# A graph layer feeding a routed expert layer: 32 instead of 44 idle products, moved ahead of a branch, and the last graph block handled in another order

### What does this kernel compute?

```python
def _rgcn_layer(x, W, self_w, b, src, dst, edge_type, num_nodes):
    xW = jnp.einsum('ni,rio->rno', x, W)                 # 2500 x 256, 8 relations
    msg = xW[edge_type, src]
    agg = jax.ops.segment_sum(msg, dst, num_segments=num_nodes)
    return agg + x @ self_w + b

def _L0_ffn_ref(h, gate_w, gate_b, w1, b1, w2, b2):
    ...
    idx = jnp.argmax(probs, axis=-1)
    prb = jnp.take_along_axis(probs, idx[:, None], axis=1)[:, 0]
    one_hot = jax.nn.one_hot(idx, E, dtype=jnp.float32)
    pos = (jnp.cumsum(one_hot, axis=0) * one_hot).sum(-1).astype(jnp.int32) - 1
    kept = pos < C
    pos_safe = jnp.where(kept, pos, C)
    buf = jnp.zeros((E, C, D), dtype=h.dtype).at[idx, pos_safe].set(x, mode='drop')
    hmid = jax.nn.relu(jnp.einsum('ecd,edf->ecf', buf, w1) + b1[:, None, :])
    ybuf = jnp.einsum('ecf,efd->ecd', hmid, w2) + b2[:, None, :]
    ...

x = x + gnn(_layernorm(x))       # two _rgcn_layer calls with a relu between
x = x + ffn(_layernorm(x))
```

### Which lines change?

On TensorE, the idle products behind the branch go, and 32 of them stand ahead of it, directly behind the products that count the tokens before. Block 18's turn and gate products move from in front of block 19's weight steps to amid them (behind steps 8 and 12 of 0 to 15). On VectorE the last chunk is added before block 18 is added to x, so both last blocks come behind the last chunk. On ScalarE the copy of block 18's turned rows and the store of its x move behind the chunk loop; both stores of x then come after the routing of the last batch.

```diff
-WHILE_CHOOSING, WHILE_LOADING = 14, 44
+WHILE_CHOOSING, WHILE_LOADING = 14, 32
...
 # ScalarE
             def route(j, nth=0):
                 for k in range(*BATCHES[j]):
-                    if nth or k == NK - 1:
+                    if nth or k >= NK - 2:
                         take_x(k, nth)
...
-                    for b in range(NK - 1) if l == 1 else ():
+                    for b in range(NK - 2) if l == 1 else ():
                         if u == added_after(b) + 1:
                             send_rows(b)
...
-                    for k in range(NK - 1) if l == 1 else ():
+                    for k in range(NK - 2) if l == 1 else ():
                         if u == gated_after(k):
                             take_x(k)
...
                 if l == 1:
                     route(LATE_BATCH)
-                    send_rows(NK - 1)
+                    for b in range(NK - 2, NK):
+                        send_rows(b)
...
 # TensorE
-                    for k in range(NK - 1) if l == 1 else ():
+                    for k in range(NK - 2) if l == 1 else ():
                         if c == gated_after(k):
                             turn_x(k)
...
-                if l == 1:
-                    gate(NK - 2)
                 for w in range(W_STEPS):
                     weight_step(S, l, NK - 1, w)
+                    if l == 1 and w == W_STEPS // 2:
+                        turn_x(NK - 2)
+                    if l == 1 and w == W_STEPS - 4:
+                        gate(NK - 2)
                 if l == 1:
                     route(LATE_BATCH)
+                    keep_busy(WHILE_LOADING)
 
                 passes = passes_of(pe)
                 with pe.If(passes > 1):
...
-            keep_busy(WHILE_LOADING)
...
 # VectorE
                     if l == 1:
-                        for b in range(NK - 1):
+                        for b in range(NK - 2):
                             if c == added_after(b):
                                 add_block(S, b)
...
                 if l == 1:
-                    add_block(S, NK - 1)
+                    for b in range(NK - 2, NK):
+                        add_block(S, b)
                     route_all(LATE_BATCH)
```

More of the change, by code:

```diff
@@ L139, in turned_until @@
 def turned_until(chunk):
-    return (sum(turn_after(b) <= chunk for b in range(NK)), sum(gated_after(k) <= chunk for k in range(NK - 1)))
+    return (sum(turn_after(b) <= chunk for b in range(NK)), sum(gated_after(k) <= chunk for k in range(NK - 2)))
 def normalised_after(k):
```

### What did one profiled run look like?

How to read it: one execution, slowest core, us unless ns; L and a number is a source line. 1 busy time by engine, 2 the same in 40 slices (tenths; PEclk the granted TensorE clock), 3 DMA queues, 4 the chain that set the end, 5 groups by cost and what they waited for, 6 DMA issues and landing times.

```text
span 1017.2 us, 23539 instructions
## 1 busy us (share of the span) xinstructions
PE 888.4 (87%) x5312; PEld 773.2 (76%) x5312; DVE 587.8 (58%) x1725; ACT 220.4 (22%) x325; POOL 644.0 (63%) x687
## 2 busy tenths in 40 slices
PE   1498897998998989699899899999999979999994
PEld 1386686886867877677678788878877769999994
DVE  6744364554544554244466565557655633799996
ACT  4011111111111111101121111112111113567562
POOL 3577777777777777277777777777777760022133
PEclk9989899998997999989899999999999998999997
DMA  8434546444446444133534434434334332554640
GB/s 257 131 113 130 177 118 192 118 116 146 120 137 208 119 147 118 55 109 115 145 107 121 148 115 149 116 117 118 116 117 116 114 131 78 177 169 134 198 126 24
DMA packets 75578, 133.85 MB, mean 132 GB/s; under 512 B 19164, under 2 KB 50937, under 8 KB 75431
## 3 DMA queue, kind: packets, MB, share of 16 engines
q0 software_dynamic: 32320, 84.73, 28.4%
q1 hardware_dynamic: 35084, 40.89, 12.8%
q10 hardware_dynamic: 8027, 6.66, 2.1%
HBM read 113.10 MB, written 22.60 MB: 133 GB/s over the span
## 4 chain that ended last, share of the span: by engine, by line
PE 45%; POOL 25%; issue 13%; DMA 9%; DVE 4%; DVEq 1%; ACTq 1%; ACT 0%; SPq 0%; POOLq 0%
POOL ring L528 25%; PE bank L859 13%; PE bank L893 12%; DMA ring<-table,src_rows 8%; PE bank L1044 5%; PE bank L1045 4%; PE bank L1046 4%; PE bank L880 2%; PE bank L939 1%; DVE accum L1256 1%; DMA rows<-in_x 1%; ACTq L707 1%; PE bank L1068 1%; DVE rows L1166 1%; PE bank L882 1%
## 5 line engine op out<-in xcount | busy, mean ns | idle before, releaser
L528 POOL DMA_INDIRECT ring<-table,src_rows x608 | 578.2, 951 | 208.5 <-issue 195.7
L859 PEld LDWEIGHTS bank<-hot,ring 128*128 128x128 f32 x2432 | 352.5, 199 | 147.1 <-DMA ring<-table,src_rows 105.2
L859 PE MATMUL bank<-hot,ring 128*128 128x112 f32 x2432 | 391.4, 290 | 72.7 <-DMA ring<-table,src_rows 55.6
L1256 DVE TENSOR_TENSOR accum<-bank,accum 128x224 f32 x626 | 245.2, 392 | 350.9 <-PE bank L859 333.4
L893 PE MATMUL bank<-weights,accum 128*128 128x256 f32 x1280 | 382.2, 396 | 0.7 <-DVE accum L1256 0.7
L893 PEld LDWEIGHTS bank<-weights,accum 128*128 128x128 f32 x1280 | 209.7, 198 | 7.4 <-DVE accum L1256 0.9
L1252 DVE TENSOR_SCALAR hot<-key_iota,key 128x112 f32<-128x112 f32 x626 | 182.7, 294 | 0.0
L579 POOL DMA_INDIRECT out<-y_out,slot_info x32 | 36.2, 1131 | 137.9 <-DVE y_out L1460 130.9
L643 ACT ACTIVATE turned_rows<-bank 128x256 f32<-128x256 f32 x40 | 15.3, 383 | 412.0 <-PE bank L871 394.5
L661 ACT ACTIVATE accum<-empty_rows 128x2048 f32<-128x2048 f32 x37 | 70.8, 1913 | 87.0 <-PE bank L893 48.0
L1044 PE MATMUL bank<-slot_hi,w_hi 128*128 128x392 f32 x128 | 43.8, 342 | 1.3 <-DVE slot_lo L1466 1.3
(11 more groups left out here) (175 smaller groups left out, 665.4 us busy)
## 6 DMA issues: line engine op xcount, KB each, us to landing
until_experts<-table SPq DMA_DIRECT2D x1280, 1.0 KB
until_experts<-table ACTq DMA_DIRECT2D x1024, 1.0 KB
w_raw<-in_L_ffn_w SPq DMA_DIRECT2D x16, 1024.0 KB, 5.8
ring<-table,src_rows POOLq DMA_INDIRECT x608
dispatched<-empty_rows SPq DMA_DIRECT2D x16, 393.5 KB
weights<-in_L_gnn_W SPq DMA_DIRECT2D x4, 1024.0 KB, 7.5
slot_rows<-dispatched SPq DMA_DIRECT2D x8, 392.0 KB
slot_res<-dispatched SPq DMA_DIRECT2D x8, 392.0 KB
```

Of the source, the lines that this page charges most:

```text
L528: pool.indirect_dma_start(ring[:, q, :], None, table[l], bass.IndirectOffsetOnAxis(ap=src_rows[:, c:c + 1], axis=0),).then_inc(L[l]["slot" ...
L859: last = nc.tensor.matmul(chunk_sum[c % SUMS][:, h, :], rows_in[:, h * 128:(h + 1) * 128], hot[:, c % HOTS, :], start=True, stop=True)
L1256: return V.tensor_tensor(at, chunk_sum[u % SUMS].rearrange("c h (r n) -> c h r n", r=R), at, ALU.add)
```

### How long did it take before?

| | before |
|---|---|
| median of 3 runs | 1018.09 us (1016.75 to 1020.52) |
| the profiled execution's own time | 1019.01 us |
| its span in the trace | 1017.2 us |
| TensorE busy | 888.4 us (87%) |
| VectorE busy | 587.8 us (58%) |
| ScalarE busy | 220.4 us (22%) |
| GpSimd busy | 644.0 us (63%) |
| mean granted TensorE clock | 0.955 of full speed |

### Did it help?

About level: a run takes 0.21% less time than it did.

| | before | changed |
|---|---|---|
| median of 20 runs | 1018.06 us (1016.41 to 1021.28) | 1016.53 us (1014.11 to 1017.86) |
| ratio to before, 95% interval | | 0.9979 (0.9971 to 0.9987) |
| span of the profiled execution | 1017.2 us | 1013.3 us |

The change makes the kernel 0.21% faster: by the ratio 2.1 us of 1018, between 1.3 and 3.0 by its interval (the two medians alone lie 1.5 us apart). The two spans differ by 3.9 us, which is more.

What follows compares the result with a forecast made beforehand. It took a chain from the last chunk to the first expert, then a full TensorE, as the bound. Gains of 5.2 and 0.7 us, less 2.5 for the clock, net 3.4: 1014.6 us, range 1011.6 to 1017.4.

Steps and rivals of the forecast that it cites:

- Who sets the turn: At the first expert's turn on TensorE: the landing of its rows, not the idle products, sets the start; 5.2 us gained.
- The new order, 0.7 us forecast: At block 19: weight steps start 1.25 us earlier, turn and gate passes give back about 0.55; landing 0.7 us earlier.
- The clock, 2.5 us forecast: At the first expert's turn and first products: about 5 us at half speed after some 3.5 us idle; 2.5 us lost.
- The way to a slower run: Over the whole first expert, clock stays at half speed: loses 8.5 us, ending near 1020.7 us; chance of slower 0.03.

### Why was the prediction right on the way and too high on the gain?

The main cause of the outcome: the turn of the first expert's rows no longer waits for idle products. Before, these ended 5.2 us after the expert's rows had landed (the turn began at 851.36 us, the next load, which waits for the rows, at 846.19); with them gone from there, the turn begins at the landing. The new order of the last blocks adds 0.3 to 0.4 us. Some 3.1 us of this gain are paid back at once, because TensorE now comes to the expert at half speed. The traces leave 2.3 us, the times 2.1: ratio 0.9979 (0.9971 to 0.9987), median 1016.53 us. The prediction gave 1014.6 us, in a range of 1011.6 to 1017.4, with a gain of 3.4.

- **Who sets the turn.** The prediction said that the landing of the rows would set the turn, for 5.2 us. It does: in the changed kernel TensorE waits 4.04 us for that transfer. With the idle products moved and the old order of the blocks kept, the time from the row in which TensorE sums the last two chunks to the turn fell from 33.09 to 28.02 us; with the whole change it is 27.63. The 5.2 us themselves are read from one execution: with 44 idle products behind the branch and only the order new, the turn began 3.6 us after the landing (849.99 and 846.37), as the idle products ran faster there.
- **The new order, 0.7 us forecast.** This term was probably too high: the traces of before and after give 0.3 to 0.4 us. The weight steps of block 19 do start 1.19 us earlier (1.25 forecast). But the turn and gate passes among them stretch these steps from the 7.15 us of 821.22 to 828.37 to the 7.85 us of 818.41 to 826.26, so that they give back 0.70 us and not 0.55. That leaves 0.5 us; another 0.14 us was lost on VectorE, where one small step of the last batch (the halving ahead of the inverse deviation) took 0.31 us and not 0.17. This last part belongs to that execution: in the three other executions with the new order the step took 0.17 to 0.19 us. Counted from the same row, the rows had landed (by the next load's issue) after 27.92 and 27.99 us in the two executions with the old order and after 27.32 to 27.71 in the four with the new one, so the term is 0.2 to 0.7 us by single executions, 0.4 by their means. With the new order alone, the kernel had a ratio of 0.9993 (0.9982 to 1.0003): not told from no gain.
- **The clock, 2.5 us forecast.** The direction was right and the size too low: 3.1 us. The forecast took a slow stretch of about 5 us, as the idle products had it before (clock 0.54 in 840 to 845 us), when they ran without a pause. In the changed kernel the granted clock is 0.74 in 840 to 845 us, 0.50 in 845 to 850 and 0.74 in 850 to 855: of its two levels, the 2.4 GHz one was lost in the 4 us without work, and it came back only at about 852.6, 8.3 us after the turn began. The turn (1.57 us) is followed there by a pause of 1.19 us until VectorE has split the rows; whether the pause made the stretch longer, no run here separates. From the turn to the first product goes 2.76 us and not 2.17; from there to the second expert's turn 11.19 and not 8.69. Together 3.09 us: the expert takes 13.95 us from the first turn to the second, and took 10.86 before.
- **That it is the clock.** With 22 idle products behind the branch in place of the 32 ahead of it, the turn came equally early (27.65 us after the last two chunks' row starts), the idle products took the half-speed stretch and ended 0.36 us before the rows were in, the first turn to the second took 10.88 us, and the kernel took 1013.48 us, ratio 0.9946 (0.9933 to 0.9959). So an early start does not by itself make the expert slower.
- **What the 32 idle products do in their new place.** Nothing that the runs show: without any of them the kernel took 1016.21 us, ratio 0.9981 (0.9966 to 0.9995), with the same 1.57 us for the turn. They end 4 us before the rows land, and the clock is gone by then. More of them in that place could hardly help. Behind the branch TensorE began 3.2 to 3.6 us late in three kernels; by an estimate from these rows, that much of the 4.04 us belongs to the branch, and idle products ahead of it could fill at most 0.9 us.
- **The way to a slower run.** It was that the clock stays down over the whole first expert. It came back after 16 of the 48 products between the two turns.

The Trainium skill, page "TensorE: Matmul & The Clock Gate", Part 1, says that full speed is not the normal state of TensorE: the slow level is, and the engine's own activity releases it. This case agrees, with a granted clock of 0.50 in 845 to 850 us, behind the idle time, and the turn at 1.57 against 0.84 us.

What stands behind the branch begins late: the first idle product there came 3.62, 3.53 and 3.16 us after the last product of the token count, in the three kernels with idle products behind it. The Trainium skill, page "Runtime: NRT & Kernel Launch", section "Instruction fetch mechanics", says that a taken branch to code that has not been fetched stalls for the fetch; no run here shows whether that is what those microseconds are.

The last digits of a single span say less: the spans of before and after differ by 3.9 us, but 1.6 of these lie ahead of the last chunk, where executions scatter by 2.7 us.

### What carries over to other kernels?

Products that only keep the clock up belong right against the work they protect, here behind the branch: they must span the idle time up to the moment at which the operand lands (0.36 us ahead of it in the fastest of these kernels, at 1013.48 us), not end 4 us ahead of it and not 5 us behind it. Look for that moment in the queue that waits for the same transfer (here the next load's issue at 846.19 us), since TensorE's own rows don't show it while it is busy. When such filler is shortened or moved, set against the gain the price of the clock at the work behind it, and read that from a row of the same work at either level.

### What did the runs show of the hardware?

- From the start of the work to full speed it took longer where the work had a pause. In the changed kernel, without any idle products, and with the idle products moved in the old order, the expert's turn is followed by a pause of 1.19 us, and the products come back to their short spacing 8.3, 7.2 and 8.8 us after the turn began. Unbroken idle products were back at a granted clock of 1.00 after some 6.0, 4.9 and 3.7 us (before, with 22 behind the branch, and with the new order alone; worked out from the stretches at 0.54, 0.82 and 0.79 in 840 to 845 us). The products differ too, so the runs do not show that the pause is the reason.
- A longer idle time did not cost more: after 11.50 us without work the turn took 1.57 us and the first turn to the second 13.43, after 4.04 us 1.57 and 13.95.
- The idle passes behind the branch did not always take as long: 88 of them took 12.91 us in the kernel before and 11.72 with the new order alone, where their code and place are the same and only the blocks ahead of them are handled in another order. The clock at 0.54 and 0.79 in 840 to 845 us goes with it; one trace of each does not show why the slow stretch was shorter.
